# Batch 0 of a seven-product (Strassen) float32 matmul: five-unit distance for P4, accumulating transfers for P4 and for P5 of rows 1 to 3, x sums of group one reordered and of group two later

## The edit

In batch 0 the order of the units is changed so that P4 of a row follows that row's P6 by five or more units (row 7 by two). Every weight form P4 with that distance, and P5 of rows 1 to 3, is then summed by an accumulating DMA of the GpSimd queue instead of by a VectorE addition. A summed P5 shares the buffer of its P1, a P4 that of its P6. The P6 minus P1 partial (`nu`) gets three homes instead of one. VectorE additions of the first units are made two units ahead instead of three, the subtraction for the second piece of x form 4 moves from unit 2 to unit 4, x form 3 is split at units 7 to 10 instead of 4 to 6, and the loads and sums of the x forms of group two are moved later. The weight load that followed the last two x pieces now goes ahead of them.

```diff
@@ -56,8 +56,13 @@
     ending = row(OT - 1, "P7", "P2") + [(b + 1, 0, "P1")] + row(OT - 1, "P3")
     if b == 0:
         units = row(0, "P1") + row(1, "P1") + row(0, "P2") + row(2, "P1") + row(1, "P2") + row(3, "P1")
-        for j in range(OT):
-            units += row(j, *(("P5", "P6", "P4") if j < 4 else ("P1", "P5", "P6", "P4")))
+        for j in range(2):
+            units += row(j, "P5", "P6")
+        units += row(2, "P5", "P6") + row(0, "P4") + row(3, "P5") + row(1, "P4") + row(3, "P6")
+        units += row(4, "P1") + row(2, "P4") + row(4, "P5", "P6") + row(3, "P4")
+        for j in range(5, OT):
+            units += row(j, "P1", "P5", "P6") + row(j - 1, "P4")
+        units += row(OT - 1, "P4")
         for j in range(OT - 1):
             units += row(j, *(("P7", "P3") if j < 2 else ("P2", "P7", "P3")))
         return units + ending
@@ -159,15 +164,16 @@
     return SEED_NO[place(b, j, "P3")]
 
 
-EYE_STEP = {0: -4, 1: -3, 3: 1, 5: 3, 7: 4, 10: 7}
+EYE_STEP = {0: -4, 1: -3, 3: 1, 5: 3, 7: 5, 9: 7, 11: 9}
 ADD_STEP, SOURCE = {}, {}
 for g, (b, j, kind) in enumerate(UNIT):
     if kind in ADD_KINDS:
         SOURCE[g] = place(b, j, {"P5": "P1", "P6": "P5", "P4": "P6", "P7": "P3"}[kind])
-        ADD_STEP[g] = g - (7 if kind == "P5" and b > 0 else 3)
+        ADD_STEP[g] = g - (7 if kind == "P5" and b > 0 else 2 if g < 12 else 3)
     if kind in EYE_KINDS:
         EYE_STEP.setdefault(g, place(b, j, "P7") - 3 if kind == "P3" else g - (4 if b == 0 else 3))
-SUMMED = [g for g, (b, j, kind) in enumerate(UNIT) if kind == "P4" and b > 0 and 0 < j < OT - 1]
+SUMMED = [g for g, (b, j, kind) in enumerate(UNIT) if (kind == "P4" and g - SOURCE[g] >= 5)
+          or (b == 0 and kind == "P5" and 0 < j < 4)]
 for g in SUMMED:
     del ADD_STEP[g]
 USED_BY = {source: g for g, source in SOURCE.items()}
@@ -198,7 +204,7 @@
 def free_step(g):
 
     if USED_BY.get(g) in SUMMED:
-        return USED_BY[g] - 1
+        return free_step(USED_BY[g])
     return max(g - 1, ADD_STEP[USED_BY[g]] if g in USED_BY else -1)
 
 
@@ -222,14 +228,14 @@
 X_OPS = {"s3": 1, "lo2": 2, "lo7": 3, "a22_a12": 4, "s4": 5, "lo3": 6,
          "lo1": 13, "s1": 14, "lo5": 15, "s2": 16, "lo4": 17, "lo6": 18}
 X_HIS = {"hi2": 1, "hi7": 2, "hi3": 3, "hi1": 7, "hi5": 8, "hi4": 9, "hi6": 10}
-X_FIRST = {("lo1", 0): 1, ("lo1", 1): 2, ("lo2", 0): 3, ("lo2", 1): 4, ("s1", 0): 5, ("s1", 1): 6,
-           ("lo5", 0): 7, ("lo5", 1): 8, ("s2", 0): 9, ("s2", 1): 10, ("lo6", 0): 11, ("lo6", 1): 12,
+X_FIRST = {("lo1", 0): 1, ("lo1", 1): 2, ("lo2", 0): 3, ("lo2", 1): 4, ("s1", 0): 5, ("lo5", 0): 6,
+           ("s1", 1): 7, ("s2", 0): 8, ("lo5", 1): 9, ("s2", 1): 10, ("lo6", 0): 11, ("lo6", 1): 12,
            ("lo4", 0): 13, ("lo4", 1): 14}
 for piece in range(2):
     for n, name in enumerate(("s3", "lo7", "a22_a12", "s4", "lo3")):
         X_FIRST[name, piece] = 14 + 5 * piece + n + 1
 X_HI_FIRST = {("hi1", 0): 1, ("hi1", 1): 2, ("hi2", 0): 3, ("hi2", 1): 4, ("hi5", 0): 5, ("hi5", 1): 6,
-              ("hi4", 0): 7, ("hi4", 1): 8, ("hi6", 0): 9, ("hi6", 1): 10,
+              ("hi6", 0): 7, ("hi6", 1): 8, ("hi4", 0): 9, ("hi4", 1): 10,
               ("hi7", 0): 11, ("hi3", 0): 12, ("hi7", 1): 13, ("hi3", 1): 14}
 
 
@@ -275,6 +281,7 @@
         nu = sb("nu", HALF_TOK, f32)
         y = [sb(f"y{i}", 2 * TOKENS, f32) for i in range(2)]
         y_hi, y_lo = sb("y_hi", 2 * TOKENS, f32r), sb("y_lo", 2 * TOKENS, f32r)
+        nus = [nu[:, :]] + [y[i][:, 3 * HALF_TOK:4 * HALF_TOK] for i in range(2)]
         b_raw = sb("b_raw", OT * 2 * RANK, f32)
         b_parts = sb("b_parts", 2 * P, f32r)
         a_raw = [sb(f"a_raw{i}", 2 * P, f32) for i in range(2)]
@@ -301,7 +308,7 @@
         hi_used, unit_done = sem("hi_used"), sem("unit_done")
         p1_copied, nu_copied = sem("p1_copied"), sem("nu_copied")
         right_copied = sem("right_copied")
-        w_summed = [sem(f"w_summed{i}") for i in range(2)]
+        w_summed = [sem(f"w_summed{i}") for i in range(4)]
         evicted = sem("evicted")
         seeded, seed_evicted = sem("seeded"), sem("seed_evicted")
         y_hi_ready, y_lo_ready = sem("y_hi_ready"), sem("y_lo_ready")
@@ -417,7 +424,9 @@
                 kh, oh = QUAD_OF[kind]
                 held = HELD_BEFORE[g]
                 if held is not None:
-                    sp.wait_ge(w_lo_ready, max(held, USED_BY[held] if USED_BY.get(held) in SUMMED else 0) + 1)
+                    if USED_BY.get(held) in SUMMED:
+                        held = USED_BY[held]
+                    sp.wait_ge(w_lo_ready, held + 1)
                     if USED_BY.get(held) in ADD_STEP:
                         sp.wait_ge(w_formed, W_FORM["add", USED_BY[held]])
                 sp.dma_start(raw_of(g)[:, :], wT[bass.ds(who, 1), kh, oh, j, :, :]
@@ -447,9 +456,9 @@
                     for g in ORDER[WSLOTS:]:
                         if ISSUE[g] == START[b] + u:
                             load_w(g, this if UNIT[g][0] == b else after)
-                    if u in (9, 10, 11, 12) and first:
-                        sp.wait_ge(x_op_done, X_FIRST["lo4", 1])
-                        load_x(b, (A11, A21, A12, A22)[u - 9], 0)
+                    if u in (10, 11, 12, 13) and first:
+                        sp.wait_ge(x_op_done, X_FIRST[("lo6", "lo6", "lo6", "lo4")[u - 10], int(u == 12)])
+                        load_x(b, (A11, A21, A12, A22)[u - 10], 0)
                     if u == 2 and prev:
                         store(b - 1, OT - 1)
                     if prev and u == 1:
@@ -459,23 +468,23 @@
                         if b * OT - OT + j >= 2:
                             sp.wait_ge(a_ready, b * OT - OT + j - 1)
                         load_a(before, j)
-                    if u == (13 if first else 6):
+                    if u == (17 if first else 6):
                         sp.wait_ge(x_op_done, x_op(b, "s3", 0))
                         load_x(b, A11, 1)
-                    if u == (15 if first else 10):
+                    if u == (19 if first else 10):
                         sp.wait_ge(x_op_done, x_op(b, "a22_a12", 0))
                         load_x(b, A12, 1)
-                    if u == (16 if first else 14):
+                    if u == (20 if first else 14):
                         sp.wait_ge(x_op_done, x_op(b, "s4", 0))
                         load_x(b, A21, 1)
-                    if u == (19 if first else 16):
+                    if u == (22 if first else 16):
                         sp.wait_ge(x_op_done, x_op(b, "lo3", 0))
                         load_x(b, A22, 1)
                     if more:
-                        if u == (21 if first else 18):
+                        if u == (23 if first else 18):
                             sp.wait_ge(x_op_done, x_op(b, "s3", 1))
                             load_x(b + 1, A11, 0)
-                        if u == 26:
+                        if u == (27 if first else 26):
                             sp.wait_ge(x_op_done, x_op(b, "s4", 1))
                             load_x(b + 1, A21, 0)
                         if u == 30:
@@ -529,9 +538,9 @@
             load_first(x_raw[A21], A21, 0, 4)
             load_first(x_raw[A22], A22, 0, 5)
             load_w(ORDER[4], first_id)
+            load_w(ORDER[5], first_id)
             load_first(a21_second, A21, 1, 6)
             load_first(a22_second, A22, 1, 7)
-            load_w(ORDER[5], first_id)
             load_w(ORDER[6], first_id)
             all_rows(row)
             for half in (1, 0):
@@ -561,7 +570,7 @@
                 kind = kind_of(g)
                 if g in SUMMED:
                     n = SUMMED.index(g)
-                    act.wait_ge(w_summed[n % 2], 16 * (n // 2 + 1))
+                    act.wait_ge(w_summed[n % 4], 16 * (n // 4 + 1))
                 elif kind in ADD_KINDS:
                     act.wait_ge(w_formed, W_FORM["add", g])
                 elif kind in EYE_KINDS:
@@ -701,29 +710,28 @@
                         split_a(b - 1, A_HI[u])
                     if prev and u == 4:
                         split_t(b - 1)
-                    if first and u in (2, 3):
-                        act.wait_ge(x_op_done, X_FIRST["s1", u - 2])
-                        split_form(4, u - 2, (x_raw[A21], a21_second)[u - 2])
-                    if first and u == 4:
-                        for i in range(2):
-                            act.wait_ge(first_x[5 + 2 * i], 16)
-                            split_form(3, i, (x_raw[A22], a22_second)[i])
-                    if first and u == 5:
-                        for i in range(2):
-                            act.wait_ge(x_op_done, X_FIRST["s2", i])
-                            split_form(5, i, (x_raw[A11], x_raw[A12])[i])
+                    if first and u in (2, 4):
+                        piece = int(u == 4)
+                        act.wait_ge(x_op_done, X_FIRST["s1", piece])
+                        split_form(4, piece, (x_raw[A21], a21_second)[piece])
```

(74 more changed lines are left out.)

## What the kernel has to compute

```python
def _L0_cond_ref(x, weight, adapter_ids):      # weight (8, 2048, 2048)
    w = weight[adapter_ids]
    return jnp.einsum('bsi,boi->bso', x, w)

def _L1_cond_ref(x, A, B, adapter_ids):        # A (8, 2048, 16), B (8, 16, 2048)
    Bx = jnp.einsum('bni,bri->bnr', x, B[adapter_ids])
    out = jnp.einsum('bnr,bor->bno', Bx, A[adapter_ids])
    return out * 1.0

x = x + _L0_cond_ref(x, L0_cond_weight, itok_B_3_7)     # x (8, 512, 2048), all float32
x = x + _L1_cond_ref(x, L1_cond_A, L1_cond_B, itok_B_3_7)
```

## Baseline

| | |
|---|---|
| time, median of 3 runs | 1396.36 us (1394.89 to 1396.46) |
| the profiled execution's own time | 1396.48 us |
| its span | 1394.9 us |
| TensorE busy (matmuls) | 1370.7 us, 98% |
| VectorE busy | 1287.3 us, 92% |
| ScalarE busy | 933.9 us, 67% |
| GpSimd busy | 89.5 us, 6% |
| DMA | 368.70 MB, mean 264 GB/s |
| mean granted TensorE clock | 0.996 |

### Profiler output for the unedited kernel

How to read it: one execution, slowest core, us unless ns; L and a number is a source line. 1 busy time by engine, 2 the same in 40 slices (tenths; PEclk the granted TensorE clock), 3 DMA queues, 4 the chain that set the end, 5 groups by cost and what they waited for, 6 DMA issues and landing times.

```text
span 1394.9 us, 25814 instructions
## 1 busy us (share of the span) xinstructions
PE 1370.7 (98%) x8963; PEld 1255.4 (90%) x8963; DVE 1287.3 (92%) x1642; ACT 933.9 (67%) x1415; POOL 89.5 (6%) x106
## 2 busy tenths in 40 slices
PE   8899999999999999999999999999999999999997
PEld 7899998899888998889988899889998899988897
DVE  7999999989998999989999899998999989999885
ACT  6345667677667777767667776677776676776663
POOL 0000001100011000110001100110001100011000
PEclk9999999999999999999999999999999999999998
DMA  7777879997799987999769998799878998789843
GB/s 271 273 243 235 283 233 271 294 284 282 251 264 301 288 281 225 297 275 304 271 212 310 285 300 269 210 317 278 294 253 240 298 290 279 255 252 289 251 146 121
DMA packets 111810, 368.70 MB, mean 264 GB/s; under 512 B 12096, under 2 KB 25408, under 8 KB 111680
## 3 DMA queue, kind: packets, MB, share of 16 engines
q1 hardware_dynamic: 97280, 314.61, 63.9%
q0 software_dynamic: 14112, 51.39, 20.4%
q10 hardware_dynamic: 288, 1.05, 0.2%
HBM read 304.09 MB, written 62.91 MB: 263 GB/s over the span
## 4 chain that ended last, share of the span: by engine, by line
PE 92%; DVE 3%; issue 2%; DMA 1%; SPq 1%; ACT 0%; POOL 0%; POOLq 0%; DVEq 0%; ACTq 0%
PE tb L1186 37%; PE tb L1199 29%; PE tb L1194 20%; PE bx L1129 4%; PE ta L1142 2%; DVE w_raw L860 1%; DMA kept<-xT 1%; DVE w_lo L863 1%; DVE form L863 1%; DVE kept L860 0%; PE bx_second L1212 0%; ACT w_hi L554 0%; SPq L521 0%; DVE kept L863 0%; PE ta L1227 0%
## 5 line engine op out<-in xcount | busy, mean ns | idle before, releaser
L554 ACT ACTIVATE w_hi<-w_raw 128x1024 fp32r<-128x1024 f32 x448 | 475.1, 1061 | 365.8 <-PE tb L1186 222.3
L863 DVE TENSOR_TENSOR w_lo<-w_raw,w_hi 128x1024 fp32r<-128x1024 f32 x448 | 547.4, 1223 | 76.8 <-ACT w_hi L554 74.7
L1186 PE MATMUL tb<-form,w_hi 128*128 128x512 f32 x2240 | 560.2, 392 | 0.0
L1199 PE MATMUL tb<-form,w_lo 128*128 128x256 f32 x3584 | 502.7, 283 | 7.5 <-DVE w_lo L863 7.3
L1199 PEld LDWEIGHTS tb<-form,w_lo 128*128 128x128 f32 x3584 | 479.4, 191 | 31.3 <-DVE w_lo L863 9.6
L1186 PEld LDWEIGHTS tb<-form,w_hi 128*128 128x128 f32 x2240 | 407.5, 189 | 78.8 <-DVE nu L860 1.1
L1194 PE MATMUL tb<-form,w_hi 128*128 128x256 f32 x2685 | 350.8, 283 | 4.7 <-ACT w_hi L554 4.0
L1194 PEld LDWEIGHTS tb<-form,w_hi 128*128 128x128 f32 x2685 | 336.7, 192 | 10.5 <-issue 3.5
L860 DVE TENSOR_TENSOR w_raw<-w_raw 128x1024 f32<-128x1024 f32 x214 | 261.3, 1221 | 0.2 <-DMA w_raw<-wT 0.2
L863 DVE TENSOR_TENSOR form<-kept,form 128x1024 fp32r<-128x1024 f32 (+2 forms) x82 | 91.3, 1117 | 3.4 <-ACT form L554 3.2
L842 POOL DMA_DIRECT2D w_raw<-wT x42 | 38.5, 917 | 839.7 <-DVE w_lo L863 837.1
(11 more groups left out here) (56 smaller groups left out, 662.3 us busy)
## 6 DMA issues: line engine op xcount, KB each, us to landing
w_raw<-wT SPq DMA_DIRECT2D x406, 512.0 KB, 5.6
kept<-xT SPq DMA_DIRECT2D x66, 512.0 KB, 6.0
outT<-y SPq DMA_DIRECT2D x56, 512.0 KB, 6.1
outT<-y POOLq DMA_DIRECT2D x56, 512.0 KB, 8.1
x_first<-xT SPq DMA_DIRECT2D x46, 512.0 KB, 6.1
w_raw<-wT POOLq DMA_DIRECT2D x42, 512.0 KB, 8.6
a_raw<-aT SPq DMA_DIRECT2D x56, 128.0 KB, 6.6
outT<-kept SPq DMA_DIRECT2D x16, 256.0 KB, 2.8
```

Of the source, the lines that this page charges most:

```text
L554: return nc.scalar.activation(out, in_, COPY)
L863: return nc.vector.tensor_tensor(out, a, b, SUB)
L1186: last = nc.tensor.matmul(pair_bank(g), weights, form[f][:, k * TOKENS:(k + 1) * TOKENS], start=begins, stop=False, skip_group_check=True)
L1199: last = nc.tensor.matmul(bank(g), w_lo[g % 2][:, k * P:(k + 1) * P], form[f][:, at(2 * k)], start=False, stop=k == KT - 1, skip_group_che ...
```

## Timing with the edit

New time over old: 0.9934, so faster.

The kernel after takes 1386.66 us (median of 6 runs, 1386.1 to 1387.16) against 1396.12 us of the kernel before (6 runs, 1394.89 to 1396.46): 9.46 us less, ratio 0.9934 with a 95% interval from 0.9921 to 0.9947. The profiled execution took 1386.62 us and its span is 1385.0 us.

The account below looks back on a forecast made before the run. The prediction took TensorE to bound the kernel almost everywhere, but in the first 140 us it waits for VectorE's late forms. 5 + 3.5 = 8.5 us off 1396.4 gave 1387.9, predicted as 1388 us, 1384.3 to 1392.3 in 8 of 10 cases.

Parts of the forecast that it names:

- That TensorE bounds the kernel from 380 us on and nothing changes there: From 380 to 1360 us: TensorE is busy 978.71 of 980 us and nothing of the change acts there.
- About 12 us less work for VectorE: First 140 us: ten weight additions (seven P4, three P5) of 1.22 us come off VectorE, about 12 us of its work.
- About 3 us at unit 4: Unit 4, low half: it no longer stands behind the wait for the second x piece, saving about 3 us.
- Unit 9 near 39.5 us instead of 44.42, a gain of 5 us: Up to unit 9: VectorE's chain gives a start near 39.5 instead of 44.42, 5 us saved, unit 4's 3 included.
- 3.5 us between unit 9 and 140 us: Of 3.37 us idle from 60 to 80 us and some 1.5 us of gaps up to 140 us, 3.5 come back.
- Accumulating transfers in time: Batch 0: transfers take 8.6 us from issue to landing, five units are 14.4 us, so they should land in time.
- the forecast's way to the other side: Batch 0: x loads share the DMA engines, transfers land 2 us late on most P4, about 1400 us; chance of slower 0.04.

## Afterwards

### Why the prediction was right

The main cause: VectorE was the bound in the first 100 us of the kernel, and ten weight additions of 1.22 us each were taken from it and given to accumulating transfers. With these ten put back on VectorE alone the kernel took 1396.9 us, so the whole gain of 9.5 us (1396.12 to 1386.66) was gone. With three of them put back it took 1389.9 us, 3.2 more than the kernel after. With the ten cut to an eighth of their columns in the kernel before, in its old order, it took 1389.9 us against 1395.8, so the relief by itself is worth 5.95 us.

The second part is a wait of VectorE. With the subtraction for the second piece of an x form put back at unit 2, where it waits for that piece's transfer, the kernel took 1389.4 us, 2.8 us more than the kernel after. The sum 5.95 + 2.8 = 8.75 us comes near the 9.46, but that is no proof of a split in two: in the new order the ten transfers are worth 10.2 us, more than the whole gain, so the parts depend on each other, and the 2.8 us were measured with a wait of 4.07 us where the kernel before had 2.51.

Point by point (a unit is one product for 128 output features, 16 matmuls with the high weights and then 8 with the low ones in this stretch, 2.88 us when nothing waits; the lead is how much earlier than before the low matmuls of the unit of the same number start):

- That TensorE bounds the kernel from 380 us on and nothing changes there: right. The lead is 8.78 us at unit 69, at 224 us, and 8.79 us at the last, unit 447.
- About 12 us less work for VectorE: right, ten additions. They turned into time at less than one to one: cutting them in the old order took 10 x (1.22 - 0.28) = 9.4 us of work from VectorE and 5.95 us from the kernel. The last gap of more than half a microsecond before, 0.98 us at unit 24 (94 us), is gone as well.
- About 3 us at unit 4: right in size. The lead there is 2.58 us, and the run that puts the wait back loses 2.8 us.
- Unit 9 near 39.5 us instead of 44.42, a gain of 5 us: too much. It starts at 40.78, a gain of 3.6. The step that was mis-sized is unit 7. The lead is 4.46 us at unit 6 and 2.59 at unit 7, which waits 2.29 us for VectorE's low part of an x form and starts at 33.12. From there two units at 2.88 us would have ended at 38.9, so the forecast had room for the wait, but its sum has no term for the clock behind it: the granted clock is 0.69 from 35 to 40 us, the eight low matmuls of unit 7 take 1.91 us instead of 1.12, and the two units take 7.66 us instead of 5.76. The long wait at unit 4 is gone, but another of about its length, with the low clock behind it, has come at unit 7.
- 3.5 us between unit 9 and 140 us: too little. The lead grows from 3.63 us at unit 9 to 8.79 us behind unit 38, 5.2 us: 3.8 between units 14 and 17, where the 3.4 us of idling from 60 to 80 us were, 1.2 by unit 24, and 0.1 net by unit 38. The forecast had counted 3.37 + 1.5 us of gaps and left 1.4 of them standing; almost none is left. That the two errors, 1.4 us too much and 1.7 too little, cancelled is luck: 8.5 us were forecast, 8.8 measured at the last unit.
- Accumulating transfers in time: right, with less room than was thought. They landed in 7.6 us (median) and 13.8 at most, and nothing waited for them. But the 14.4 us of five units are not the room: from issue to ScalarE's reading it is 9.7 to 13.5 us for the seven P4, and the closest landed some 0.9 us ahead. So late landings, the forecast's way to the other side, were nearer than it said, though nothing of them shows in the time. The DMA engines were busier, 0.88 instead of 0.75 of the first 140 us.
- The new order by itself was not priced in the prediction. It gives nothing by itself: with the order and the later places of the x sums kept and all sums of batch 0 on VectorE, the kernel is 0.08% slower than before, and the interval reaches from 0.02% faster to 0.18% slower. Whether the later places of group two's sums matter, or the weight load that now goes ahead of the last two x pieces, was not tried alone. Between units 14 and 17 a bound can be read: with VectorE relieved in the old order, 12.49 us became 9.88, and 8.65 in the kernel after, so the rest of the change adds at most 1.2 us there.

The 1.22 us of one addition, on which the forecast of 12 us less work rests, is also what the Trainium skill gives ("VectorE: DVE Perf Modes", in its section on the TRN2 errata): its formula for a float32 tensor_tensor, (N + 151) / 0.96 ns, is 1224 ns for N = 1024. The trace agrees, with 1221 ns on average in the kernel before.

The last 1.1 us of the span's 9.9 lie behind the last unit, and no run shows that they are the change's. From the start of the last unit's low half to the end it is 15.6 us before and 14.5 after, and in the four experiments, with the same closing code, 14.5 to 15.3. A part is the clock: TensorE waits 1.59 us there in all six kernels, and in the kernel before the clock is low right behind that wait (0.51 from 1383.93 to 1385.00 us), in the kernel after only one microsecond later (0.98 from 1375.14 to 1376.20, then 0.50). The 24 matmuls of the last low-rank product took 4.8 us before and 4.4 after.

### What to carry to other kernels

Where two engines make the operands of a third, count the work of the stage in which the third idles, not of the whole kernel: the engine at 92% over all was the bound for only 100 us, and ten instructions less there were worth 6 us in the old order and 10 in the new one. An accumulating DMA can take over an addition in a chain at no cost in time when the order leaves room for its landing. Count that room from the issue, which waits for the source buffer's last reader, to the first reader of the sum: here five units of 2.9 us left 10 to 13 us, for landings of 5 to 9, and 14 where three were issued together. The order without the transfers gave nothing here; the transfers at a shorter distance were not tried. In a strict queue, put an instruction that waits for a transfer behind what doesn't. And where a long wait of TensorE goes and another comes in its place, put the low clock behind it into the sum as well.

### What the runs showed of the hardware

In all six kernels measured, the first long wait of TensorE behind the start (1.96 to 4.15 us, between 23 and 34 us) was followed by some microseconds at a low granted clock. In the kernel after, the two units behind it took 7.66 us, from the start of unit 7 at 33.12 us to that of unit 9 at 40.78, where 2 x 2.88 = 5.76 is usual. About 0.3 us of the difference is a second wait, for the other half of the same x form; the other 1.6 us go with the low clock.

```profile
34.40 1.54 PEld L1212 LDWEIGHTS tb<-form,w_hi 128*128 128x128 f32 x8 [0.30 <-DVE form L874]
```

Stretches at the low clock, of the kernel before, the kernel after (two) and the one with the subtraction back at unit 2:

```profile
25.00:30.00 5.00, 4.07 (x23) 4.07 (x24) 5.00 (x6) 4.30 (x6) 0.00 (x0) 0.66 0.36 109
```

```profile
35.00:40.00 5.00, 5.00 (x32) 5.00 (x32) 4.22 (x6) 1.93 (x2) 0.86 (x1) 0.69 1.03 234
```

```profile
36.00:37.00 1.00, 1.00 (x7) 1.00 (x6) 1.00 (x2) 0.00 (x0) 0.86 (x1) 0.50 1.04 274
```

```profile
25.00:30.00 5.00, 2.22 (x10) 2.22 (x11) 4.93 (x6) 2.27 (x3) 2.08 (x3) 0.64 0.71 125
```

The granted clock has two levels, 1.2 and 2.4 GHz, which are 0.5 and 1.0 here: a single microsecond within the stall shows 0.50, and a stretch of 5 us at 0.64 to 0.69 mixes both. The length of a wait does not tell whether the clock falls. A wait of 2.02 us in the kernel before, which ended at 63.86 us, was followed by no fall (1.00 from 60 to 80 us), while one of 1.96 us at unit 4 of the kernel before with cut additions was (0.83 from 20 to 30 us). A wait of 1.59 us near the end was followed by the low clock in the kernels before and after, while one of 1.58 us at unit 26 with the ten additions back was not (1.00 from 102 to 106 us). What does tell is open.
